# Reciprocal and sigmoid by Exp and Ln on ScalarE, six expert pairs there instead of eight, loads over two queues and a new order

## The chip, the cores and the metric

The kernel runs on all eight cores of one Trainium2 chip, every core on its own batch of 1024 tokens of 128 features (float32); the cores exchange nothing. The metric is the device time in microseconds of the slowest core.

## The reference

`x` passes three blocks, each with a layer norm in front and a residual behind it. Blocks one and three are the same mixture of eight experts with half weight; block two is a recurrent attention.

```
x = x + 0.5 * ffn(layernorm(x))
x = x + attn(layernorm(x))
x = x + 0.5 * ffn(layernorm(x))

ffn(x):  scores = x @ gate_w + gate_b;  comb = the two best scores of a token, 0 elsewhere
         h = relu(x @ w1[e] + b1[e]);   out = sum over e of comb[e] * (h @ w2[e] + b2[e])

attn(x): x_sh = x, one token later
         key, value = x*tm + x_sh*(1 - tm)        (tmk, tmv)
         rec = sigmoid(x*tmr + x_sh*(1 - tmr))
         k, v, r = key @ Wk.T, value @ Wv.T, rec @ Wr.T
         per token:  q = max(u + k, w);  e1 = exp(-w - q);  e2 = exp(u + k - q)
                     a = e1*a + e2*v;  b = e1*b + e2;  wkv = a / b
         out = (wkv * r) @ Wo.T + bo
```

## The kernel before

Each core cuts its 1024 tokens into four units (0 to 3) of 256 tokens, two tiles of 128 each. A unit goes through the first experts (block 0), the attention, and the second experts (block 1). The eight experts are four pairs; pair number j runs from 0 to 31: j = 4*unit + pair for block 0, and 16 more for block 1. All tiles lie in on-chip memory; the matrix products of a pair go into one bank of PSUM.

What sets the order is the table `ORDER`, written by hand: a list of steps `name.number`. Each engine has a program that walks the list and issues, in this order, the steps that it knows. Within an engine nothing overtakes; between engines semaphores wait for the step that makes an input or empties a bank. So a step that stands early on an engine and waits holds up all that stands behind it on this engine.

The steps, by engine:

- TensorE (PE): `up.j` (six products of 128x256, float32 split in a high and a low part, into one of three Z banks), `down.j` (four products into one of two O banks), `yT0`, `yT1`, `y2T` (transposes of the normalised tiles), `score`, `cT`, `bias` (the gate), `kv.u` and `r.u` (key and value, and receptance, into the bank AT), `o.u` (output projection). At the start `keep_busy` issues products of the identity.
- VectorE (DVE): `stat`, `mom`, part of the `norm` steps, `lo` (low part of a transposed tile), `sc`, `best`, `comb` (gate), `xb` (adds bias and residual), `sum.j` (four instructions: O times the gate weight, added to the running sum, L702), `mix_k`, `mix_v`, `mix_r`, `scanB.u` and `scanA.u` (the recurrences b and a, L742), `ev`, `rcp0.u` and `rcp1.u` (reciprocal of b, one tile each, L750), `wkv.0` (L727), `wkvr.u` (wkv times r, L766), `x2.u` (L772, the residual after the attention, from which block 1 of the unit starts).
- ScalarE (ACT): `relu.j` (two instructions, L534), `hi`, `y2`, `cC` (copies out of PSUM), the other `norm` steps, `dec.u` (four instructions: e2 and e1), `tanh.u` (L543), `wa.j` (four instructions, L496: for the pairs in `SCALED` it multiplies O by the gate weight into S, where VectorE has `sum.j` for the others).
- GpSimd (POOL): `rstd` (power of -0.5), `fold.j` and `join.j` (add up S of a `wa` pair), `cs`, `x1b`, `diffP`, `wkvP` (wkv of units 1 to 3, L463).
- SyncE (SP) and ScalarE's queue issue the loads; SP stores the result per tile.

The sigmoid is taken as (tanh(z/2) + 1)/2: the receptance product takes half of Wr, and the constant part, half of each row sum of Wr, is one product at the start (`wrh`, `rsum`, `rsumC`) that L766 adds. `tanh` and `exp` are in the one table set that is loaded (L476). Per unit the attention runs along `y2`, `diff`, `mix`, `kv`, `dec`, `scanB`, `rcp`, `scanA`, `wkv`, `wkvr`, `o`, `x2`; `scanB.u` goes on from the last column of `scanB.(u-1)`.

Of the kernel before, what the change touches and what calls it, by code (L numbers as in the profile page):

```python
# [35 lines left out]
ORDER = """
zero.1 zero.0 stat0.0 mom0.0 rstd0.0 vectors.0 gatew.0 norm0.0 w1hi.0 yT0.0 w1lo.0 hi0.0 lo0.0 up.0 w1hi.1 score0.0
relu.0 w1lo.1 stat0.1 up.1 w1hi.3 mom0.1 w1hi.2 neg0.1 w1lo.3 rstd0.1 relu.1 w1lo.2 up.3 sc0.0 best0.0 up.2 comb0.0
norm0.1 stat0.2 cs0.0 down.0 stat0.3 b2hi.0 mom0.3 relu.3 mom0.2 yT0.1 rstd0.3 wrh.0 cT0.0 b2lo.0 rsum.0 down.1
hi0.1 rsumC.0 neg0.2 cC0.0 lo0.1 relu.2 rstd0.2 norm0.3 bias0.0 up.6 xb0.0 sum.0 score0.1 relu.6 up.5 norm0.2 sc0.1  # L40
down.2 sum.1 relu.5 up.7 best0.1 sum.2 down.3 relu.7 comb0.1 up.4 sum.3 cs0.1 yT0.2 relu.4 down.5 x1b.0 statL.0
hi0.2 cT0.1 momL.0 down.4 lo0.2 cC0.1 rstdL.0 wa.5 up.10 normL.0 score0.2 relu.10 fold.5 up.8 sc0.2 join.5 best0.2
y2T.0 comb0.2 relu.8 bias0.1 down.6 cs0.2 xb0.1 y2.0 sum.4 up.9 up.11 relu.9 sum.6 down.8 relu.11 diff.0 down.7
mix_k.0 wa.8 mix_v.0 yT0.3 mix_r.0 kv.0 hi0.3 sum.7 fold.8 down.9 join.8 dec.0 statL.1 x1b.1 cT0.2 down.10 momL.1
negL.1 lo0.3 rstdL.1 wa.9 scanB.0 up.13 ev.0 tanh.0 rcp1.0 down.11 fold.9 cC0.2 relu.13 rcp0.0 join.9 bias0.2 up.14
normL.1 xb0.2 r.0 relu.14 scanA.0 up.12 sum.10 score0.3 relu.12 y2T.1 up.15 sc0.3 y2.1 wkv.0 down.12 diffP.1 best0.3
wkvr.0 relu.15 comb0.3 mix_k.1 o.0 cs0.3 wa.12 mix_v.1 sum.11 kv.1 fold.12 cT0.3 x2.0 down.13 dec.1 x1b.2 statL.2
stat1.0 join.12 down.14 momL.2 mom1.0 negL.2 neg1.0 cC0.3 mix_r.1 rstd1.0 wa.13 bias0.3 scanB.1 ev.1 tanh.1 down.15
rcp1.1 fold.13 norm1.0 join.13 rcp0.1 yT1.0 r.1 hi1.0 rstdL.2 xb0.3 lo1.0 up.19 scanA.1 normL.2 sum.14 up.16 wkvP.1
relu.19 y2T.2 wkvr.1 score1.0 y2.2 sum.15 up.18 relu.16 diffP.2 o.1 relu.18 mix_v.2 up.17 mix_k.2 x2.1 x1b.3 kv.2  # L50
sc1.0 relu.17 best1.0 stat1.1 down.16 dec.2 comb1.0 mom1.1 cs1.0 statL.3 down.17 neg1.1 mix_r.2 rstd1.1 momL.3 wa.16
cT1.0 scanB.2 ev.2 norm1.1 rcp0.2 fold.16 down.18 cC1.0 join.16 negL.3 tanh.2 yT1.1 rcp1.2 bias1.0 r.2 hi1.1 rstdL.3
lo1.1 up.22 xb1.0 scanA.2 up.20 normL.3 sum.17 wkvP.2 up.21 relu.20 wkvr.2 y2T.3 score1.1 sum.18 y2.3 down.20
relu.21 diffP.3 sc1.1 relu.22 o.2 mix_k.3 best1.1 down.19 mix_v.3 comb1.1 x2.2 kv.3 cs1.1 wa.20 mix_r.3 stat1.2
cT1.1 up.23 dec.3 mom1.2 fold.20 sum.19 down.21 join.20 neg1.2 store.0 cC1.1 scanB.3 rstd1.2 tanh.3 bias1.1 down.22
relu.23 xb1.1 ev.3 sum.21 norm1.2 r.3 yT1.2 rcp1.3 down.23 hi1.2 lo1.2 up.24 sum.22 up.25 relu.24 rcp0.3 score1.2
# [894 lines left out]
```

## Time and profile before

| | |
|---|---|
| median of 3 runs | 93.26 us (93.1 to 95.8) |
| profiled execution | 93.16 us; span of its slowest core (5) 91.3 us |
| busy in the span | PE 79.6, DVE 74.6, ACT 56.5, POOL 38.4 us |

The page shows the slowest core. Busy time counts instructions that run; a matmul's end is modelled, so PE's share is too high. Rows begin with the start and the duration, or with the line, engine and operation; `<-` names the engine and line that ended an idle time.

### The profile page before, as it was taken

The numbers are of one execution on the slowest core, as the hardware profiler recorded it, in microseconds if no ns is written. First come the engines' busy times: TensorE is split into PE (matmuls) and PEld (weight loads), VectorE is DVE, ScalarE is ACT, GpSimd is POOL, SyncE is SP. The second block draws the span as 40 slices with busy tenths as digits, with TensorE's granted clock in tenths as the row PEclk, the third lists the DMA queues.
The fourth block names the chain that finished last, engine by engine and source line by source line (L and its number), as shares of the span: only waits on it lengthen the run. The fifth ranks groups of instructions, "written<-read, shape, count | busy, mean of one in ns | idle before, by whom it ended". The sixth has DMA issues, their size and how long they took to land.

```text
span 91.3 us, 2024 instructions; the slowest of 8 cores (88.6 to 91.3 us)
## 1 busy us (share of the span) xinstructions
PE 79.6 (87%) x582; PEld 73.7 (81%) x582; DVE 74.6 (82%) x296; ACT 56.5 (62%) x159; POOL 38.4 (42%) x90
## 2 busy tenths in 40 slices
...
## 3 DMA queue, kind: packets, MB, share of 16 engines
q1 hardware_dynamic: 2688, 2.23, 7.9%
...
q8 instruction: 5, 0.08, 0.4%
...
## 4 chain that ended last, share of the span: by engine, by line
DVE 30%; PE 29%; issue 15%; POOL 13%; ACT 5%; DMA 5%; DVEq 0%; POOLq 0%
DVE OUT L702 13%; PE O L879 9%; DMA pack<-packed 5%; PE Z L853 5%; PE Z L857 4%; PE Z L854 4%; POOL XA L445 3%; POOL fold L431 3%; PE TR L818 2%; POOL rstd_L L410 2%; DVE X L702 2%; DVE comb L666 2%; DVE XB L677 2%; POOL X1B L450 1%; ACT y_hi L519 1%
## 5 line engine op out<-in xcount | busy, mean ns | idle before, releaser
L879 PE MATMUL O<-w_f,H 128*128 128x128 f32 x252 | 34.3, 282 | 2.7 <-ACT S L496 1.5
L879 PEld LDWEIGHTS O<-w_f,H 128*128 128x128 f32 x252 | 31.3, 195 | 4.4 <-issue 4.3
L534 ACT ACTIVATE H<-Z,pack 128x256 f32<-128x256 f32 x64 | 26.4, 477 | 11.7 <-PE Z L857 11.7
L853 PE MATMUL Z<-y_hi,w_hi 128*128 128x256 f32 x64 | 20.8, 325 | 0.3 <-ACT y_hi L519 0.2
L857 PE MATMUL Z<-y_lo,w_hi 128*128 128x256 f32 x64 | 19.4, 303 | 0.0
L854 PE MATMUL Z<-y_hi,w_lo 128*128 128x256 f32 x64 | 18.8, 294 | 0.0
L853 PEld LDWEIGHTS Z<-y_hi,w_hi 128*128 128x128 f32 x64 | 13.1, 204 | 1.1 <-ACT y_hi L519 1.1
L857 PEld LDWEIGHTS Z<-y_lo,w_hi 128*128 128x128 f32 x64 | 13.1, 204 | 0.6 <-DVE y_lo L631 0.5
L854 PEld LDWEIGHTS Z<-y_hi,w_lo 128*128 128x128 f32 x64 | 13.1, 205 | 0.0
L702 DVE SCALAR_TENSOR_TENSOR OUT<-O,comb,OUT 128x128 f32<-128x128 f32 x42 | 12.6, 344 | 0.6
L702 DVE SCALAR_TENSOR_TENSOR X<-O,comb,X 128x128 f32<-128x128 f32 x36 | 10.2, 342 | 0.2
L496 ACT ACTIVATE S<-O,comb 128x128 f32<-128x128 f32 x32 | 9.1, 373 | 1.9 <-DVE comb L666 1.8
L423 POOL CAST comb_split<-comb 128x32 fp32r<-128x32 f32 x8 | 1.8, 226 | 16.6 <-DVE comb L666 16.6
L431 POOL TENSOR_TENSOR fold<-S 128x256 f32<-128x256 f32 x8 | 6.0, 750 | 5.7 <-ACT S L496 5.5
L519 ACT ACTIVATE y_hi<-TR 128x256 fp32r<-128x256 f32 x8 | 3.1, 384 | 7.0 <-PE TR L818 7.0
L750 DVE RECIPROCAL rcp<-B_ 128x128 f32<-128x128 f32 x8 | 7.2, 928 | 0.0
L410 POOL TENSOR_TENSOR rstd<-var_eps,minus_half 128x2 f32<-128x2 f32 x8 | 6.2, 774 | 0.7
L818 PE MATMUL TR<-ident,Y 128*128 128x128 f32 x16 | 3.3, 286 | 3.0 <-DVE Y L623 2.4
L800 PE MATMUL O<-ident 128*128 128x128 f32 x20 | 4.3, 382 | 1.7 <-POOL ident L394 1.6
L598 DVE BATCH_NORM_STATS2 st<-X 128x6 f32<-128x128 f32 x16 | 3.7, 280 | 2.2 <-DMA X<-x 2.2
L800 PEld LDWEIGHTS O<-ident 128*128 128x128 f32 x20 | 3.9, 287 | 1.9 <-POOL ident L394 1.6
L818 PEld LDWEIGHTS TR<-ident,Y 128*128 128x128 f32 x16 | 1.8, 140 | 4.0 <-DVE Y L623 2.8
...
## 6 DMA issues: line engine op xcount, KB each, us to landing
...
```

What stands on the lines that cost most here:

```text
L410: nc.gpsimd.tensor_tensor(rstd[k][:, here(u)], var_eps[k][:, here(u)], minus_half[:], ALU.pow).then_inc(rstd_made[k], 1)
L431: nc.gpsimd.tensor_tensor(fold[:, n % S_RING], S[:, n % S_RING, 0:UNIT], S[:, n % S_RING, UNIT:2 * UNIT], ALU.add).then_inc(fold_made, 1)
L496: last = nc.scalar.activation(S[:, n % S_RING, at:at + P], o_bank(j)[:, at:at + P], ACT.Copy, scale=comb[f][:, u * TILES + c, e:e + 1])
L534: last = nc.scalar.activation(h_slot(j)[:, toks(k)], z_bank(j)[:, toks(k)], ACT.Relu, bias=b1_col[:, e:e + 1])
L702: nc.vector.scalar_tensor_tensor(out=dst[:, t], in0=out_bank(j, c)[:, k * UNIT + c * P:k * UNIT + (c + 1) * P], scalar=comb[f][:, t, e:e + ...
L750: nc.vector.reciprocal(rcp[:, n], B_[:, n]).then_inc(rcp_made, 1)
L800: nc.tensor.matmul(O[0][:, 0:P], ident[:], ident[:], start=True, stop=True)
L818: last = nc.tensor.transpose(TR[:, c * P:(c + 1) * P], Y[k][:, n], ident[:])
L853: nc.tensor.matmul(z, w1_hi[:, e], y_hi[f][:, toks(u)], start=True, stop=False)
L854: nc.tensor.matmul(z, w1_lo[:, e], y_hi[f][:, toks(u)], start=False, stop=False)
L857: last = nc.tensor.matmul(z, w1_hi[:, e], y_lo[f][:, toks(u)], start=False, stop=True)
L879: last = nc.tensor.matmul(out_bank(j, c)[:, at:at + P], h_slot(j)[:, at:at + P], w2_f[:, PAIR * p + k], start=True, stop=True)
```

## The change

The reciprocal of b becomes exp(-ln(b)): `lnB.u` and `rcp.u` on ScalarE, each over the 256 tokens of the unit, in place of the two VectorE instructions. The sigmoid becomes exp(-ln(1 + exp(-z))): `sgE.u`, `sgL.u`, `sgX.u` on ScalarE in place of `tanh.u`; with it the halved Wr, its row sum and the addition in `wkvr` go. One table set that has both functions is loaded once, by a written instruction.

`SCALED` now lists experts, not pairs, so that half a pair could be listed; all that is listed are whole pairs. ScalarE has the pairs 5, 8, 9, 12, 16 and 20; 13 and 24, which were there too, are on VectorE.

The first pair of w1 is issued by ScalarE as its first instruction, ahead of the table load, pack and the x of units 1 and 2; w2 comes in two parts. On VectorE `vectors.0` stands behind `norm0.0`. On TensorE each step waits first for its bank and then for its inputs. `FILL` and `RSTD_ON_ACT` are empty.

```diff
-SCALED = (((), (1,), (0, 1), (0, 1)), ((0,), (0,), (0,), ()))
+SYNC_LOADS = ('x.0', 'w1.11', 'w1.23', 'w2.01', 'w2.23', 'x.3', 'att')
+ACT_LOADS = ('w1.00', 'pack', 'x.1', 'x.2', 'b2')
+SCALED = (((), (2, 3), (0, 1, 2, 3), (0, 1)), ((0, 1), (0, 1), (), ()))
...
-            act.wait_ge(zeroed, 1)
-            nc.scalar.activation(table_out[:], table_in[:], ACT.Exp)
-            act.dma_start(pack[:], packed).then_inc(pack_in, 16)
-            load(act, 1)
...
+            load(act, ACT_LOADS[0])
+            nc.scalar.preload_act_table_set("natural_log_exp_and_others")
+            for what in ACT_LOADS[1:]:
+                load(act, what)
...
-            def receptance(u):
+            def sigmoid_exp(u):
                 act.wait_ge(mix_made["r"], nth("mix_r", u))
-                nc.scalar.activation(rec[:, toks(u)], mixed_in["r"][:, toks(u)], ACT.Tanh, scale=0.5).then_inc(rec_made, 1)
+                nc.scalar.activation(rec_log[:, toks(u)], mixed_in["r"][:, toks(u)], ACT.Exp, scale=-1.0).then_inc(rec_exp_made, 1)
+            def sigmoid_log(u):
...
+                nc.scalar.activation(rec_log[:, toks(u)], rec_log[:, toks(u)], ACT.Ln, bias=one_col[:, 0:1]).then_inc(rec_log_made, 1)
+            def sigmoid(u):
+                act.wait_ge(rec_log_made, nth("sgL", u))
+                nc.scalar.activation(rec[:, toks(u)], rec_log[:, toks(u)], ACT.Exp, scale=-1.0).then_inc(rec_made, 1)
+            def denominator_log(u):
+                act.wait_ge(b_made, nth("scanB", u))
+                nc.scalar.activation(log_b[:, toks(u)], B_[:, toks(u)], ACT.Ln).then_inc(log_b_made, 1)
+            def reciprocal(u):
+                act.wait_ge(log_b_made, nth("lnB", u))
+                nc.scalar.activation(rcp[:, toks(u)], log_b[:, toks(u)], ACT.Exp, scale=-1.0).then_inc(rcp_made, 1)
...
-            def reciprocal(k):
-                def step(u):
-                    dve.wait_ge(b_made, nth("scanB", u))
-                    n = slice(u * UNIT + k * P, u * UNIT + (k + 1) * P)
-                    nc.vector.reciprocal(rcp[:, n], B_[:, n]).then_inc(rcp_made, 1)
...
-                nc.vector.scalar_tensor_tensor(out=wkvr[:, toks(u)], in0=AT_K, scalar=r_half_sum[:, 0:1], in1=wkv[:, toks(u)],
-                                               op0=ALU.add, op1=ALU.mult).then_inc(wkvr_made, 1)
+                nc.vector.tensor_tensor(wkvr[:, toks(u)], AT_K, wkv[:, toks(u)], ALU.mult).then_inc(wkvr_made, 1)
```

Of the table `ORDER` one line before, and the line now that has the same place in the attention of unit 0:

```diff
-negL.1 lo0.3 rstdL.1 wa.9 scanB.0 up.13 ev.0 tanh.0 rcp1.0 down.11 fold.9 cC0.2 relu.13 rcp0.0 join.9 bias0.2 up.14
+x1b.1 cT0.2 wa.9 up.15 rstdL.1 scanB.0 up.13 ev.0 lnB.0 scanA.0 sgX.0 rcp.0 r.0 cC0.2 relu.15 wkv.0 bias0.2 fold.9
```

What this does to the engines shows at three places. In a row stand the line, the operation and the tiles.

VectorE, the attention of unit 0, from `scanB.0` (B_) to `wkvr.0`, before:

```order
L742 SCALAR_TENSOR_TENSOR B_<-e1,e2 128x256
L733 TENSOR_TENSOR ev<-AT,e2 128x256
L750 RECIPROCAL rcp<-B_ 128x128 x2
L677 TENSOR_TENSOR XB0<-SM,XA0 128x256
L742 SCALAR_TENSOR_TENSOR A_<-e1,ev 128x256
L702 SCALAR_TENSOR_TENSOR X1<-O0,comb0,XB0 128x128 x2
L702 SCALAR_TENSOR_TENSOR X1<-O0,comb0,X1 128x128 x2
L643 SCALAR_TENSOR_TENSOR sc_part0<-SM,half_bias 128x16
L646 SCALAR_TENSOR_TENSOR sc0<-SM,sc_part0 128x2x8
L727 TENSOR_TENSOR wkv<-A_,rcp 128x256
L654 MAX best0<-sc0 128x8 x2
L766 SCALAR_TENSOR_TENSOR wkvr<-AT,r_half_sum,wkv 128x256
```

and now, up to `x2.0` and the `xb0.2` behind it:

```order
L828 SCALAR_TENSOR_TENSOR B_<-e1,e2 128x256
L819 TENSOR_TENSOR ev<-AT,e2 128x256
L828 SCALAR_TENSOR_TENSOR A_<-e1,ev 128x256
L813 TENSOR_TENSOR wkv<-A_,rcp 128x256
L835 TENSOR_TENSOR wkvr<-AT,wkv 128x256
L699 TENSOR_SCALAR neg_mean_L<-mv_L 128x2
L840 TENSOR_TENSOR X2<-TR,X1B 128x256
L762 TENSOR_TENSOR XB0<-SM,XA0 128x256
```

The reciprocals are gone, and the other work that stood between the two scans and `wkvr` (`xb0.2`, a pair of sums, a gate score) now stands behind it.

ScalarE, the same place, from `dec.0` (e2, e1) on, before:

```order
L551 ACTIVATE e2<-AT,w_minus_u 128x256
L552 ACTIVATE e1<-AT,u_minus_w 128x256
L554 ACTIVATE e2<-e2 128x256
L556 ACTIVATE e1<-e1,neg_2w 128x256
L496 ACTIVATE S<-O1,comb0 128x128 x4
L543 ACTIVATE mixed_r<-mixed_r 128x256
L525 ACTIVATE combT0<-SM 128x128
L534 ACTIVATE H<-Z0,pack 128x256 x2
```

and now, with `sgE.0` and `sgL.0` (rec_log) ahead and `lnB.0`, `sgX.0`, `rcp.0` behind:

```order
L592 ACTIVATE rec_log<-mixed_r 128x256
L598 ACTIVATE rec_log<-rec_log,one_col 128x256
L634 ACTIVATE e2<-AT,w_minus_u 128x256
L635 ACTIVATE e1<-AT,u_minus_w 128x256
L637 ACTIVATE e2<-e2 128x256
L639 ACTIVATE e1<-e1,neg_2w 128x256
L544 ACTIVATE S<-O1,comb0 128x128 x4
L607 ACTIVATE log_b<-B_ 128x256
L602 ACTIVATE mixed_r<-rec_log 128x256
L611 ACTIVATE rcp<-log_b 128x256
L573 ACTIVATE combT0<-SM 128x128
L582 ACTIVATE H<-Z2,pack 128x256 x2
```

Five activations stand where one stood, three of them between the scan of b and the next relu.

VectorE, the last unit, from the sums ahead of `x2.3` (X2) to `lo1.3` (y_lo1), before:

```order
L766 SCALAR_TENSOR_TENSOR wkvr<-AT,r_half_sum,wkv 128x256
L702 SCALAR_TENSOR_TENSOR OUT<-O0,comb1,OUT 128x128 x4
L772 TENSOR_TENSOR X2<-TR,X1B 128x256
L598 BN_STATS st_1<-X2 128x6 x2
L607 BN_AGGR mv_1<-st_1 128x2 x2
L677 TENSOR_TENSOR XB1<-SM,XA1 128x256
L702 SCALAR_TENSOR_TENSOR OUT<-O1,comb1,XB1 128x128 x2
L702 SCALAR_TENSOR_TENSOR OUT<-O1,comb1,OUT 128x128 x2
L623 TENSOR_SCALAR Y_1<-X2,mv_1,rstd_1 128x128 x2
L702 SCALAR_TENSOR_TENSOR OUT<-O0,comb1,OUT 128x128 x4
L631 TENSOR_TENSOR y_lo1<-TR,y_hi1 128x256
```

and now:

```order
L840 TENSOR_TENSOR X2<-TR,X1B 128x256
L751 MATCH_REPLACE comb1<-best1,sc1 128x10 x2
L683 BN_STATS st_1<-X2 128x6 x2
L692 BN_AGGR mv_1<-st_1 128x2 x2
L788 SCALAR_TENSOR_TENSOR OUT<-O1,comb1,OUT 128x128 x4
L708 TENSOR_SCALAR Y_1<-X2,mv_1,rstd_1 128x128 x2
L762 TENSOR_TENSOR XB1<-SM,X2 128x256
L716 TENSOR_TENSOR y_lo1<-TR,y_hi1 128x256
```

`sum.23` has moved from ahead of `x2.3` to behind it, and all sums of unit 2 (24 to 27) now stand behind `lo1.3`, where only 27 stood.

## Rows read from the trace of the kernel before

**Rows 1.** The page's head and its part 1: busy us, share, instructions.

```profile
span 91.3 us, 2024 instructions; the slowest of 8 cores (88.6 to 91.3 us)
PE 79.6 (87%) x582; PEld 73.7 (81%) x582; DVE 74.6 (82%) x296; ACT 56.5 (62%) x159; POOL 38.4 (42%) x90
```

**Rows 2.** The cores view: span and mean granted TensorE clock.

```profile
core 1: 88.7 us, clock 1.000
core 5: 91.3 us, clock 0.955
```

**Rows 3.** Busy time by stage, core 5; the first line names the columns.

```profile
core 5: us, PE busy (x) PEld busy (x) DVE busy (x) ACT busy (x) POOL busy (x), PEclk, DMA share, GB/s
8.00:28.00 20.00, 20.00 (x146) 19.86 (x146) 14.98 (x76) 12.91 (x36) 7.77 (x19) 0.83 0.14 48
28.00:72.00 44.00, 40.94 (x308) 37.01 (x307) 42.73 (x150) 34.45 (x99) 23.28 (x45) 1.00 0.01 4
72.00:91.30 19.30, 13.51 (x109) 12.39 (x107) 14.14 (x58) 6.51 (x19) 3.98 (x9) 0.96 0.08 23
```

**Rows 4.** Groups by line and shape: busy us, mean ns, idle before and its releaser.

```profile
L750 DVE RECIPROCAL rcp<-B_ 128x128 f32<-128x128 f32 x8 | 7.2, 928 | 0.0
L766 DVE SCALAR_TENSOR_TENSOR wkvr<-AT,r_half_sum,wkv 128x256 f32<-128x256 f32 x4 | 1.9, 476 | 0.0
L733 DVE TENSOR_TENSOR ev<-AT,e 128x256 f32<-128x256 f32 x4 | 1.6, 400 | 0.0
L742 DVE TENSOR_TENSOR_SCAN A_<-e,A_,ev 128x256 f32<-128x256 f32 x3 | 2.1, 710 | 0.0
L496 ACT ACTIVATE S<-O,comb 128x128 f32<-128x128 f32 x32 | 9.1, 373 | 1.9 <-DVE comb L666 1.8
L534 ACT ACTIVATE H<-Z,pack 128x256 f32<-128x256 f32 x64 | 26.4, 477 | 11.7 <-PE Z L857 11.7
L543 ACT ACTIVATE mixed_r<-mixed_r 128x256 f32<-128x256 f32 x4 | 1.7, 428 | 0.0
L554 ACT ACTIVATE e<-e 128x256 f32<-128x256 f32 x4 | 1.7, 415 | 0.0
L556 ACT ACTIVATE e<-e,neg_2w 128x256 f32<-128x256 f32 x4 | 2.0, 503 | 0.0
L463 POOL TENSOR_TENSOR wkv<-A_,rcp 128x256 f32<-128x256 f32 x3 | 2.2, 738 | 5.2 <-DVE A_ L742 5.2
```

**Rows 5.** VectorE's timeline, unit 0: start us, duration us.

```profile
34.51 1.75 DVE L750 RECIPROCAL rcp<-B_ 128x128 f32<-128x128 f32 x2
36.22 0.43 DVE L677 TENSOR_TENSOR XB<-SM,XA 128x256 f32<-128x256 f32 x1
...
39.02 0.48 DVE L766 SCALAR_TENSOR_TENSOR wkvr<-AT,r_half_sum,wkv 128x256 f32<-128x256 f32 x1
```

**Rows 6.** VectorE's timeline: a pair of sums, and the last unit.

```profile
60.13 1.12 DVE L702 SCALAR_TENSOR_TENSOR OUT<-O,comb,OUT 128x128 f32<-128x128 f32 x4
61.16 0.17 DVE L643 SCALAR_TENSOR_TENSOR sc_part<-SM,half_bias 128x16 f32<-128x16 f32 x1
...
74.51 0.41 DVE L772 TENSOR_TENSOR X<-TR,X1B 128x256 f32<-128x256 f32 x1
...
88.60 0.73 DVE L702 SCALAR_TENSOR_TENSOR OUT<-AT,comb,OUT 128x128 f32<-128x128 f32 x2
```

**Rows 7.** The timeline of the start, core 5.

```profile
1.06 0.42 ACTq L477 DMA_DIRECT2D pack<-packed  x1
...
5.39 0.16 DVE L580 TENSOR_TENSOR u_minus_w<-pack 128x1 f32<-128x1 f32 x1 [1.45 <-DMA pack<-packed]
...
5.88 0.60 DVE L623 TENSOR_SCALAR Y<-X,mv,rstd 128x128 f32<-128x128 f32 x2
```

**Rows 8.** The same norm step on core 1.

```profile
5.03 0.60 DVE L623 TENSOR_SCALAR Y<-X,mv,rstd 128x128 f32<-128x128 f32 x2 [0.41 <-POOL rstd L410]
```

**Rows 9.** TensorE's timeline, the last transpose of block 1.

```profile
78.35 0.44 PE L818 MATMUL TR<-ident,Y 128*128 128x128 f32 x2 [1.47 <-DVE Y L623]
```

More of the change, by code:

```diff
@@ L36 @@
 ORDER = """
[L37 to L41, printed above, removed]
@@ L47 @@
[L47 to L51, printed above, removed]
@@ L52 @@
[L52 to L56, printed above, removed]
@@ L57 @@
-relu.25 down.24 scanA.3 sc1.2 wkvP.3 up.27 best1.2 comb1.2 up.26 wkvr.3 cs1.2 wa.24 sum.23 o.3 cT1.2 relu.26 fold.24
-x2.3 store.1 down.25 cC1.2 stat1.3 relu.27 join.24 mom1.3 bias1.2 down.26 rstd1.3 xb1.2 sum.25 norm1.3 sum.26 yT1.3
-down.27 hi1.3 lo1.3 score1.3 up.28 sc1.3 best1.3 up.29 comb1.3 relu.28 sum.27 cs1.3 up.30 relu.29 cT1.3 down.28
-store.2 cC1.3 relu.30 bias1.3 down.29 xb1.3 sum.28 up.31 relu.31 sum.29 down.30 sum.30 down.31 sum.31 store.3
+zero.1 zero.0 stat0.0 mom0.0 rstd0.0 gatew.0 w1hi.0 norm0.0 w1lo.0 yT0.0 vectors.0 hi0.0 lo0.0 w1hi.1 up.0 w1lo.1
@@ new lines @@
+yT1.0 statL.2 down.13 best0.3 momL.2 comb0.3 cs0.3 hi1.0 ev.1 wa.12 rstdL.2 lo1.0 scanB.1 up.16 sgX.1 scanA.1
+score1.0 lnB.1 relu.16 r.1 negL.2 fold.12 sc1.0 up.19 best1.0 rcp.1 comb1.0 normL.2 wkvP.1 cT0.3 down.16 cC0.3
+join.12 wkvr.1 bias0.3 o.1 wa.16 cs1.0 xb0.3 up.17 sum.13 relu.19 up.18 fold.16 x2.1 relu.17 down.14 join.16 stat1.1
+relu.18 mom1.1 y2T.2 rstd1.1 down.15 sum.14 y2.2 cT1.0 neg1.1 sum.15 down.17 cC1.0 diffP.2 norm1.1 bias1.0 mix_r.2
+down.18 mix_v.2 sgE.2 mix_k.2 sgL.2 yT1.1 x1b.3 statL.3 kv.2 hi1.1 xb1.0 sgX.2 momL.3 lo1.1 rstdL.3 sum.17 dec.2
```

254 lines of the change are left out of this document (158 added, 96 removed).

## The prediction, made before the changed kernel ran

> **What bounds the kernel now.** I read the page's busy times first [rows 1]: TensorE 87%, VectorE 82%, ScalarE 62% of a span of 91.3 us. Such shares mix stages, so the busy time by stage comes next [rows 3]. The reader is to see three stages there. From 8 to 28 us TensorE is busy all the time (20.00 of 20.00) and VectorE is not (14.98). From 28 to 72 us VectorE is the full one: 42.73 of 44.00 us, with TensorE at 40.94 (modelled ends, so less in truth) and ScalarE at 34.45. From 72 us on nobody is full: one unit alone is left and the steps wait for one another. A saving on VectorE is therefore worth its time in the middle stage, nothing in the first, and in the last only what stands on the chain of the last unit.
>
> The cores view gives the second thing [rows 2]: core 5, the slowest, took 91.3 us at a granted clock of 0.955, core 1 88.7 us at 1.000. The difference is made early. In [rows 3] the clock is 0.83 from 8 to 28 us and 1.00 in the middle. On core 5 the first norm began at 5.88 us, held up by small steps that had waited for `pack` until 5.39 [rows 7]; on core 1 it began at 5.03 and waited for `rstd`, not for a load [rows 8]. So up to 2.6 us of the measured time are a late start and a lower clock on one core.
>
> The profiled execution took 93.16 us, 1.86 us more than its span, and is 0.10 us under the median of 93.26. The sum is made against 93.16.
>
> **The change, part by part.**
>
> *Reciprocals off VectorE.* The two instructions of a unit begin at 34.51 and the next row at 36.22 [rows 5]: 1.71 us, four times, 6.8 us. (The busy time in [rows 4], 8 x 928 ns = 7.4, counts overlaps.) All of it lies at or after 34 us, where VectorE is full.
>
> *`wkvr` without an addition.* 476 ns against 400 ns for a plain product that reads the same bank (`ev`) [rows 4]: 0.3 us over four units. The halved Wr and its sum go too, but in the first stage, under TensorE's full row: nothing.
>
> *Two more pairs on VectorE.* A pair of sums starts at 60.13, the next row at 61.16 [rows 6]: 1.03 us, twice, 2.1 us more. Net, VectorE loses 6.8 + 0.3 - 2.1 = 5.0 us.
>
> *Work moved behind `x2.3`.* The end hangs on `x2.3`, from which the last unit of experts begins. `sum.23` (1.03) and `comb1.2` (some 0.3: two matches, small ones like the 0.17 in [rows 6]) move behind it, and of the two new pairs one, 24, is behind it as well. So VectorE's queue ahead of `x2.3` shrinks by 6.8 + 0.3 - 1.03 + 1.03 + 0.3 = 7.4 us; what is behind it grows by 2.4 us. From `x2.3` to the end of the last sum it is 74.51 to 89.33, 14.8 us [rows 6], of which seven pairs of sums are 7.2 us. VectorE was busy 14.14 of the last 17.3 us before the end of its work [rows 3], and TensorE stood 1.47 us ahead of the last transpose because of `norm1.3` [rows 9], which two pairs of sums preceded. Now only `sum.23` does. I take it that the 2.4 us go into those holes but for 0.3 us (bounds 0, if all fits, and 1.5).
>
> *ScalarE's new work.* Per unit three exponentials and two logarithms for one tanh. The trace of before has no Ln; the nearest rows are Exp with constant factors, 415 ns, and with a bias column, 503 ns [rows 4]. I take these: 4 x 415 + 503 - 428 = 1.73 us, four units 6.9 us, less 8 x 373 ns for the two pairs that leave: +3.9 us on 56.5. If an Ln took twice an Exp it would be 3.3 us more; for less than the plain Exp I see no reason, as no row of this width on ScalarE in [rows 4] is cheaper. In the middle stage ScalarE has 44.0 - 34.45 = 9.6 us of holes [rows 3], and 11.7 us of its waits are for TensorE's `up` [rows 4]. So the work fits, but not everywhere in time: next.
>
> *The wait that comes in.* VectorE never waited for its own reciprocal. Now `wkv` and `wkvr` wait for `lnB` and `rcp` in ScalarE's queue, and for units 1 to 3 for POOL's product (738 ns, [rows 4]); a wait of VectorE there holds up the sums, and through the O banks TensorE. With a hand-over of about 0.1 us each (an estimate from the step between rows in a timeline):
> - Unit 0: behind `scanB` VectorE has only `ev` and `scanA`, 0.40 + 0.71. ScalarE needs Ln, `sgX`, Exp, 3 x 0.415, and 0.3 of hand-overs, and may first have to finish `wa.9` (4 x 373 ns). Wait 0.5 to 1.5, I take 1.0. Then `x2.0` stands right behind `wkvr.0` and needs `o.0`: two products like the transposes of [rows 9], 0.44, and hand-overs: 0.6.
> - Unit 1: cover `scanA` and seven small gate steps, about 1.45; chain Ln 0.415, a `relu` pair that stands between (2 x 477 less overlap, 0.84), Exp 0.415, POOL 0.74, hand-overs 0.3: 2.7. Wait 1.25.
> - Units 2 and 3: cover 0.40 + 0.71 + 1.03 (a pair of sums) and 0.4 of small steps, 2.5 us; chain 1.9 to 2.25. No wait, but 0.3 for `o.3` ahead of `x2.3`.
>
> Together 3.2 us; bounds 1.0 (all of ScalarE early) and 6.0 (units 2 and 3 wait as unit 1 does, and 0.3 more at `o.1`).
>
> A rule of the skill speaks against this part. The Trainium skill, "ScalarE: Activation LUTs", section "What it computes", says to use VectorE's reciprocal instead of ScalarE's function of that name, for its accuracy. By that rule the 6.8 us would stay where they are and the time would be about 93; this case's rows price the same columns at 1.71 us on the full engine and 2 x 415 ns on the other, and the change takes Ln and Exp, not that function.
>
> *Loads.* `vectors` (three small steps, 5.39 to 5.60) goes behind the norm: 0.2 us on core 5. `gatew`, which needs `pack` as well, stays ahead of it, and `pack`, issued at 1.06 before [rows 7], now stands behind 128 KB of w1 in its queue. If it lands in time, core 5 starts like core 1, 0.85 us earlier, and may keep its clock, 2.6 us in all [rows 2]; if it is later still, I lose 0.6. I take -0.9, a third of the gain, since one of eight cores will often still be late. The other loads are wanted later than they land.
>
> By the Trainium skill, "Trainium Kernel Development and Optimization", section "Key Constraints", loads issued from several engines share the same 16 DMA engines and save only issue time. By it this term would be at most one issue, the 0.42 us of [rows 7], and the sum 88.9.
>
> *Sum.* 93.16 - 7.4 + 3.2 + 0.3 - 0.9 = 88.4 us.
>
> **The rivals.**
>
> *Waits short, clock kept.* ScalarE runs ahead of the scans, so the new waits are 1.6, and no core starts late (-2.2): 93.16 - 7.4 + 1.6 + 0.3 - 2.2 = 85.5. For it: the holes of 9.6 us. Against it: five activations in one queue with the relus, and eight cores of which the slowest counts.
>
> *ScalarE's queue eats the gain.* Every unit waits as unit 1 does and again for its `o`: 4 x (1.25 + 0.6) = 7.4. Then 93.16 - 7.4 + 7.4 + 0.3 - 0.9 = 92.6, no change. For it: 0.415 per step only holds if nothing is ahead, and ScalarE's queue can't pass a waiting step. Against it: in units 2 and 3 the order puts a pair of sums between.
>
> *TensorE's clock falls in the middle (slower).* On TensorE `r.0`, `bias0.2` and `o.0` now stand one behind the other, so that TensorE stands while ScalarE and VectorE make `wkvr.0`, some 1.5 us, about the hole of [rows 9]. If the clock is then granted as on core 5 from 8 to 28 us, a stretch costs 20.0 x (1 - 0.83) = 3.4 us [rows 3]. One such fall gives 91.8; from two on it decides: 88.4 + 6.8 = 95.2. Against it: the middle stage of before holds 1.00 with 3 us of holes, though in shorter pieces.
>
> A reload of tables is no rival: ScalarE's program has one load.
>
> **How the numbers follow.** A measurement of this kernel can tell about 2% from no change, 91.4 to 95.1. I give the forecast (86.5 to 90.5) 0.57, short waits 0.23, the eaten gain together with one fall of the clock 0.13, several falls 0.07. The first two are faster: 0.80; the third is within 2%: 0.13; the last slower: 0.07. The time predicted is 88.4. The range goes down to 85.0, just under the first rival (its lower third left out, 0.06), and up to 91.9, taking in one fall of the clock and leaving out most of the eaten gain and all of the last (0.14).
>
> **What would show each step right or wrong.** VectorE's busy time should fall from 74.6 to about 69.7 us, ScalarE's rise to about 60; the groups of Ln and Exp should read 410 to 510 ns; VectorE should show waits for `rcp` or POOL's `wkv` at units 0 and 1 of 1 us each, and none over 0.5 at units 2 and 3; `x2.3` should start some 4 to 5 us earlier than 74.5, and from there to the end it should still be about 15 us. The first norm should begin between 5.0 and 5.9 us on the slowest core. I am wrong if ScalarE has no holes left in the middle, if TensorE is the full engine there (then VectorE's 5 us buy less), or if the clock falls behind `o.0`.

## The result and the profile after

The changed kernel took 96.77 us (median of 4 runs, 96.2 to 99.7) against 93.18 us before: ratio 1.039, interval [1.030, 1.048]. It is slower by 4%, where 88.4 us, faster by 5%, was forecast. In one of the four runs (99.71 us) half of the chip ran at a lower granted clock, as now and then with any kernel here; ratios, and differences in us between kernels, leave such runs out, medians do not.

The page's head and part 1 of the changed kernel, and its cores view:

```profile
span 94.3 us, 2019 instructions; the slowest of 8 cores (90.7 to 94.3 us)
PE 81.9 (87%) x580; PEld 75.4 (80%) x580; DVE 70.3 (74%) x294; ACT 59.8 (63%) x166; POOL 34.8 (37%) x86
```
```profile
core 1: 94.3 us, clock 0.992
core 4: 90.7 us, clock 0.999
```

The work came out as the sum said: VectorE 74.6 to 70.3 us, ScalarE 56.5 to 59.8 [rows 1]. The logarithms take what exponentials take, 0.43 us and with a bias column 0.51 (groups by line, core 1; the exponential `rcp` reads like `log_b`):

```profile
L598 ACT ACTIVATE rec_log<-rec_log,one_col 128x256 f32<-128x256 f32 x4 | 2.0, 506 | 0.2
L607 ACT ACTIVATE log_b<-B_ 128x256 f32<-128x256 f32 x4 | 1.7, 431 | 0.0
```

Busy time by stage of the changed kernel on core 1 answers to [rows 3]. In the middle stage no engine is full any more, VectorE 37.82 of 44.00:

```profile
28.00:72.00 44.00, 39.49 (x297) 35.74 (x296) 37.82 (x150) 37.20 (x108) 23.79 (x48) 1.00 0.02 5
```

Where the time went is read from landmarks on VectorE, on core 1 in both kernels, since its clock was full before [rows 2]. Its timeline before (start us, duration us): the first statistics, `xb0.0`, `x2.0` to `x2.3`, the last sum.

```profile
2.96 0.49 DVE L598 BATCH_NORM_STATS2 st<-X 128x6 f32<-128x128 f32 x2 [2.10 <-DMA X<-x]
...
14.16 0.42 DVE L677 TENSOR_TENSOR XB<-SM,X 128x256 f32<-128x256 f32 x1
...
38.87 0.41 DVE L772 TENSOR_TENSOR X<-TR,X1B 128x256 f32<-128x256 f32 x1
...
48.89 0.41 DVE L772 TENSOR_TENSOR X<-TR,X1B 128x256 f32<-128x256 f32 x1
...
59.99 0.41 DVE L772 TENSOR_TENSOR X<-TR,X1B 128x256 f32<-128x256 f32 x1
...
71.86 0.41 DVE L772 TENSOR_TENSOR X<-TR,X1B 128x256 f32<-128x256 f32 x1
...
85.97 0.73 DVE L702 SCALAR_TENSOR_TENSOR OUT<-AT,comb,OUT 128x128 f32<-128x128 f32 x2
```

The same view of the changed kernel, with the first norm and the statistics of unit 1 besides:

```profile
3.96 0.49 DVE L683 BATCH_NORM_STATS2 st<-X 128x6 f32<-128x128 f32 x2 [3.10 <-DMA X<-x]
...
6.02 0.60 DVE L708 TENSOR_SCALAR Y<-X,mv,rstd 128x128 f32<-128x128 f32 x2 [0.93 <-POOL rstd L454]
...
10.58 0.49 DVE L683 BATCH_NORM_STATS2 st<-X 128x6 f32<-128x128 f32 x2 [2.00 <-DMA X<-x]
...
19.57 0.42 DVE L762 TENSOR_TENSOR XB<-SM,X 128x256 f32<-128x256 f32 x1 [1.75 <-PE SM L942]
...
40.81 0.42 DVE L840 TENSOR_TENSOR X<-TR,X1B 128x256 f32<-128x256 f32 x1 [0.79 <-PE TR L983]
...
75.57 0.42 DVE L840 TENSOR_TENSOR X<-TR,X1B 128x256 f32<-128x256 f32 x1 [0.30 <-PE TR L983]
...
91.65 0.73 DVE L788 SCALAR_TENSOR_TENSOR OUT<-AT,comb,OUT 128x128 f32<-128x128 f32 x2
```

Three stretches follow. **Start** to `xb0.0`: 14.16 to 19.57, 5.4 us lost (core 1 is the worst core here). **Middle**, `xb0.0` to `x2.3`: 57.70 to 56.00, 1.7 us won. **Tail**, `x2.3` to the end of the last sum: 14.84 to 16.81 us, 2.0 lost. Together 5.7 us, the difference of the two spans of core 1 (88.7, 94.3). The time of a run is that of its slowest core, and before that was core 5, whose `xb0.0` came at 16.82. From it to core 1 now the start lost 2.75 us, and the whole 3.05 (spans 91.3 and 94.3). On cores at full clock middle and tail repeat within 0.05 us in each kernel, so a few tenths can be read there that the run times can't tell.

In the middle VectorE has 6.7 us less to do and stands idle 5.0 us more. Stretch and busy times on core 1, columns as in [rows 3], before and changed:

```profile
14.16:71.86 57.70, 54.33 (x421) 50.05 (x419) 54.55 (x205) 43.58 (x126) 29.40 (x59) 1.00 0.01 4
```
```profile
19.57:75.57 56.00, 51.16 (x390) 46.66 (x389) 47.83 (x192) 45.19 (x131) 25.82 (x52) 1.00 0.02 4
```

### The profile page after: what moved, and what is told of

The parts are those of the page before. It is cut to its first block and busy times, and to the rows that moved or that the text cites. A ratio compares the mean times of both kernels' runs of the same rounds, so it can differ in the third digit from the quotient of the medians.

```text
span 94.3 us, 2019 instructions; the slowest of 8 cores (90.7 to 94.3 us)
## 1 busy us (share of the span) xinstructions
PE 81.9 (87%) x580; PEld 75.4 (80%) x580; DVE 70.3 (74%) x294; ACT 59.8 (63%) x166; POOL 34.8 (37%) x86
## 5 line engine op out<-in xcount | busy, mean ns | idle before, releaser
L957 PE MATMUL O<-w_f,H 128*128 128x128 f32 x252 | 35.4, 287 | 1.0 <-DVE X L788 0.5
L957 PEld LDWEIGHTS O<-w_f,H 128*128 128x128 f32 x252 | 32.2, 200 | 2.3 <-DVE X L788 1.1
L788 DVE SCALAR_TENSOR_TENSOR OUT<-O,comb,OUT 128x128 f32<-128x128 f32 x46 | 13.7, 344 | 1.1 <-PE O L957 0.4
L788 DVE SCALAR_TENSOR_TENSOR X<-O,comb,X 128x128 f32<-128x128 f32 x40 | 11.4, 343 | 0.6 <-DVE X L788 0.5
L544 ACT ACTIVATE S<-O,comb 128x128 f32<-128x128 f32 x24 | 6.8, 373 | 2.0 <-PE O L957 1.5
L869 PE MATMUL O<-ident 128*128 128x128 f32 x20 | 5.4, 444 | 2.1 <-POOL ident L436 1.6
L869 PEld LDWEIGHTS O<-ident 128*128 128x128 f32 x20 | 4.6, 327 | 2.5 <-POOL ident L436 1.6
L481 POOL TENSOR_TENSOR fold<-S 128x256 f32<-128x256 f32 x6 | 4.7, 779 | 3.3 <-ACT S L544 3.3
L716 DVE TENSOR_TENSOR y_lo<-TR,y_hi 128x256 fp32r<-128x256 f32 x8 | 3.3, 415 | 3.3 <-ACT y_hi L567 3.3
L452 POOL TENSOR_SCALAR var_eps<-mv 128x2 f32<-128x2 f32 x8 | 1.8, 223 | 9.1 <-DVE mv L692 8.9
## 6 DMA issues: line engine op xcount, KB each, us to landing
pack<-packed ACTq DMA_DIRECT2D x1, 78.5 KB, 3.3
```

What stands on the lines that cost most here:

```text
L481: nc.gpsimd.tensor_tensor(fold[:, n % S_RING], S[:, n % S_RING, 0:UNIT], S[:, n % S_RING, UNIT:2 * UNIT], ALU.add).then_inc(fold_made, 1)
L544: last = nc.scalar.activation(S[:, n % S_RING, at:at + P], o_bank(j)[:, at:at + P], ACT.Copy, scale=comb[f][:, u * TILES + c, e:e + 1])
L788: nc.vector.scalar_tensor_tensor(out=dst[:, t], in0=out_bank(j, c)[:, k * UNIT + c * P:k * UNIT + (c + 1) * P], scalar=comb[f][:, t, e:e + ...
L869: nc.tensor.matmul(bank[:, 0:P], ident[:], ident[:], start=True, stop=True)
L957: last = nc.tensor.matmul(out_bank(j, c)[:, at:at + P], h_slot(j)[:, at:at + P], w2_f[:, PAIR * p + k], start=True, stop=True)
```

## The experiments

All names below are steps of the order table. Where a run starts from "the changed kernel with the old loads", that is the first one.

**The loads.**

```diff
-SYNC_LOADS = ('x.0', 'w1.11', 'w1.23', 'w2.01', 'w2.23', 'x.3', 'att')
-ACT_LOADS = ('w1.00', 'pack', 'x.1', 'x.2', 'b2')
+SYNC_LOADS = ('x.0', 'w1.00', 'w1.11', 'w1.23', 'w2.03', 'x.2', 'x.3', 'att')
+ACT_LOADS = ('pack', 'x.1', 'b2')
```


> The changed kernel with the loads of before: same queues, same order of loads. Theory L (the loads cost the time): in the changed kernel's trace the first tile landed at 3.96 us instead of 2.96 and the tokens of unit 1 at 10.58, and xb0.0 began at 15.9 to 19.6 us on the cores instead of 14.2. If this is the cause, xb0.0 goes back to about 14.5 us on every core and the time falls by 2 to 4 us, to 92.5 to 94.5. Theory O (the new order and the work on ScalarE cost it): the start goes back, but the time stays within 1 us of 96.8, since the stages behind it wait anyway.

The second run gave the kernel before the new loads (w1's first pair at the head of ScalarE's queue, x.2 there too, w2 in two parts).

> The kernel before with the loads of the changed one (first pair of w1 at the head of ScalarE's queue, pack and two parts of x behind it, w2 in two parts), all else as before. Theory L: the first tile lands about 1 us later, the norm of unit 0 begins at about 6.0 us, and the time rises by 1.5 to 4 us, to 94.7 to 97. Theory O: within 1 us of 93.2.

The third moved only `w1.00` of the changed kernel back to SP.

> The changed kernel (96.8 us) with one load moved back: the first 128 KB of w1 are issued by SP behind x.0 again, and ScalarE's queue begins with pack; x.2 stays on ScalarE's queue and w2 in two parts. Theory: the w1 load ahead of pack and x.1 is what makes the start late (first tile, pack, x.1 of unit 1): back to 93.8 to 94.3. Rival: x.2 and the split w2 are what cost, as more transfers are in flight beside the first tile: 95.5 or more.

Measured: 93.80 us, 1.010 [1.002, 1.018] of before; 95.30, 1.026 [1.017, 1.035]; 94.37, 1.008 [1.003, 1.013]. So the new loads cost some 2.4 us on the old kernel and 2.7 on the new one (1.039 against 1.010), and putting back the one load at the head of ScalarE's queue wins nearly all of it back (1.008). ScalarE and its DMA queue (ACTq) in the first microseconds, core 1, before:

```profile
0.72 1.28 ACT L476 ACT_TABLE_LOAD   x1 [0.72 <-PEq L943]
1.06 0.42 ACTq L477 DMA_DIRECT2D pack<-packed  x1
```

and changed:

```profile
0.72 0.44 ACTq L399 DMA_DIRECT2D w_f<-w  x1
1.20 1.28 ACT L526 ACT_TABLE_LOAD   x1 [1.20 <-PEq L1018]
1.23 0.47 ACTq L401 DMA_DIRECT2D pack<-packed  x1
```

SP issues `x.0` at 0.73 in every kernel. Before, nothing went out beside it until 1.06, since the table load stood ahead of `pack`, and the first statistics began at 2.90 to 3.22 us on the eight cores. With 128 KB of w1 issued at the same moment they began at 3.79 to 4.63 (second run: 3.89 to 4.85), and `x.1`, now behind w1 and `pack`, was waited for until 10.58 on core 1 (8.53 with the old loads), which held up unit 1's norm on ScalarE and the relus behind it.

TensorE's pace hangs on the first tile as well. Until its first real products TensorE multiplies the identity (`keep_busy`). Before, on core 1, these products run without a stop; in the changed kernel they stop to wait for the first statistics (start us, duration us, core 1, before and changed):

```profile
1.61 4.23 PE L800 MATMUL O<-ident 128*128 128x128 f32 x18 [1.61 <-POOL ident L394]
```
```profile
4.59 2.24 PE L869 MATMUL O<-ident 128*128 128x128 f32 x8 [0.47 <-DVE st L683]
```

Behind that, on five of the eight cores (1, 2, 5, 6, 7), the `up` products start 0.21 us apart until some 14 to 17.5 us; on cores 3 and 4 they are 0.12 apart from 8.6 on, on core 0 from 10.7. The changed kernel, core 1 and then core 3:

```profile
13.25 0.41 PE L930 MATMUL Z<-y_hi,w_hi 128*128 128x256 f32 x1
13.47 0.41 PE L931 MATMUL Z<-y_hi,w_lo 128*128 128x256 f32 x1
```
```profile
11.50 0.28 PE L930 MATMUL Z<-y_hi,w_hi 128*128 128x256 f32 x1
11.62 0.28 PE L931 MATMUL Z<-y_hi,w_lo 128*128 128x256 f32 x1
```

The slow pace is that of core 5, where the granted clock reads 0.50 from 10 to 14 us, the lower of TensorE's two levels (1.2 GHz); on the other four the clock's row reads 1.00 all the same. Before, one core kept this pace (core 5, which had stood 0.94 us for its late norm, until some 14.7 us), with the old loads in the new order two (cores 5 and 7, until some 14). In each of the three profiles the slowest core is one of them. That the stop is the cause is not shown: core 1 with the old loads stops for 0.49 us and is quick from 8.6 on.

**Arithmetic without the order, order without the arithmetic.** The changed kernel's steps in the order, pairs and loads of before, with lnB and rcp in the places of the two reciprocals, sgE, sgL and sgX in that of tanh; and the changed kernel with the reciprocal on VectorE:

```diff
-"lnB": denominator_log, "rcp": reciprocal,            (ScalarE)
+"rcp": reciprocal,                                    (VectorE, 256 columns)
```


> Only the arithmetic changed: the kernel before, its loads, its order and its eight pairs on ScalarE, with Ln and Exp on ScalarE at the places where the reciprocals and tanh stood (three activations at tanh's place, Ln at that of the first reciprocal, Exp at that of the second). As first forecast, VectorE's 7.1 us in the full middle stage are worth most of themselves: 86.5 to 89. If ScalarE's queue eats it (its 23 more activations, in order with the relus and the 9.1 us for eight pairs), 92 to 95.

> The changed kernel with the reciprocal back on VectorE, one instruction of 256 columns per unit at the place in VectorE's order where rcp stands in the table (behind scanA); sigmoid, loads and order as changed. If VectorE is still what the middle waits for, its 6.8 us come back: 101 to 104. If the chain Ln, Exp on ScalarE is what the middle waits for, the time stays or falls: 95 to 97.

Measured: 97.98 us, 1.053 [1.040, 1.066]; and 104.65 (102.9 to 105.6), 7.0 more than the changed kernel. Neither half pays alone: in the old order the steps on ScalarE make the middle 60.6 us and more in place of 57.7, and in the new order reciprocals on VectorE make it 63.0 and more in place of 56.0 (in part by the clock, which averages 0.93 to 0.98 on the eight cores). In the second run TensorE stands 5.6 us for `wkvr`, in the changed kernel 0.8 (waits of TensorE, core 3; us in total, times, longest):

```profile
PE TR L986 <- DVE wkvr L838: 5.6, 3, 2.3
```

**Is it the new wait, or ScalarE's queue?** First `wkv` was made from the decay `e2`, made long before, with ScalarE's work kept; then four of ScalarE's five new steps were left out as well.

```diff
-    dve.wait_ge(rcp_made, nth("rcp", u))
-    nc.vector.tensor_tensor(wkv..., A_..., rcp..., ALU.mult)
+    dve.wait_ge(e2_made, nth("dec", u))
+    nc.vector.tensor_tensor(wkv..., A_..., e2..., ALU.mult)      # and the same on POOL
```


> The changed kernel with the loads of before (93.8 us), in which wkv is A times the decay e2 (made long before) in place of A times rcp: ScalarE still computes the logarithm and the reciprocal of every unit at the same place, but nobody waits for them. The output is therefore wrong in its attention part. Theory: the new chain on ScalarE is what VectorE's idle time between x b0.0 and x2.3 hangs on (8.2 us there against 3.2 us before); then 2 to 4 us come back, about 91. Rival: the idle time belongs to other waits that the new order made (the score and bias products, POOL's joins, ScalarE's upper halves), and the rows named rcp and wkv add to 0.8 us; then under 1 us comes back, 93 or more.

> The changed kernel with the loads of before (93.8 us) with four of ScalarE's five new instructions of each unit left out: no sgE, sgL, lnB, rcp; sgX is one exponential of mix r, and wkv is A times the decay. The output's attention part is therefore wrong. ScalarE has 16 instructions or about 7.2 us less; the order of all else is kept. Theory: ScalarE's queue (not the wait for rcp by name, which the run without it showed to be free) holds VectorE and TensorE up in the middle: from xb0.0 to x2.3 it takes 53.5 us or less in place of 56.0, and the time is 91.5 or less. Rival: the order itself, that is which steps TensorE and VectorE have to pass in turn, sets those 56.0 us: they stay above 55.3, and the time above 93.

Measured: 1.007 [1.003, 1.011] and 1.010 [1.004, 1.015] of before, like the 1.010 without the edit; from `xb0.0` to `x2.3` 55.95 and 55.79 us in place of 56.0. ScalarE's busy time fell by 5.4 us in the second and bought 0.2. Both named theories fell: neither the wait for `rcp` nor ScalarE's queue holds the middle up. The waits for `o.0` (0.8 us) and for POOL's `wkv` (0.6) stood in both runs as without the edit, so what these cost is not shown. What stays in the waits of the second run (VectorE, then TensorE, core 3, 15 to 72 us) are hand-overs of other steps:

```profile
DVE XB L760 <- PE SM L940: 1.2, 2, 0.9
...
DVE XB L760 <- POOL XA L498: 0.8, 2, 0.6
```
```profile
PE TR L890 <- ACT Y L558: 2.0, 2, 1.5
PE TR L981 <- DVE wkvr L833: 1.0, 2, 0.7
```

**Was VectorE the bound at all?** The kernel before, with its eight reciprocals left out and nothing put in their place:

```diff
-rcp1.0 ... rcp0.0 ... rcp1.1 ... rcp0.1 ... (all eight)
-    wkv = A_ * rcp
+    wkv = A_ * e2
```


> The kernel before, its order, loads and tanh, with the eight reciprocals left out and wkv made of A times the decay (the attention part of the output is therefore wrong): 6.8 us less on VectorE, and nothing added on any engine. Theory of the prediction: VectorE was the full engine in the middle, so nearly all of it comes back: x2.3 51 to 52 us behind xb0.0 in place of 57.7, time 87 to 88. Rival: behind VectorE stood a chain over TensorE, ScalarE and POOL, which is nearly as long, so that only a part comes back whatever takes the reciprocals' place: x2.3 53.5 us or more behind xb0.0, time 89.5 to 92.

Measured: 93.59 us, 0.995 [0.985, 1.005] of before. This run decides on the first step of the forecast. VectorE's timeline, core 6 (span 88.1 us):

```profile
14.24 0.42 DVE L676 TENSOR_TENSOR XB<-SM,X 128x256 f32<-128x256 f32 x1
...
38.94 0.41 DVE L771 TENSOR_TENSOR X<-TR,X1B 128x256 f32<-128x256 f32 x1
...
48.90 0.41 DVE L771 TENSOR_TENSOR X<-TR,X1B 128x256 f32<-128x256 f32 x1
...
59.99 0.41 DVE L771 TENSOR_TENSOR X<-TR,X1B 128x256 f32<-128x256 f32 x1
...
71.50 0.42 DVE L771 TENSOR_TENSOR X<-TR,X1B 128x256 f32<-128x256 f32 x1
```

`x2.0`, `x2.1` and `x2.2` stand where they stood, to 0.1 us; only `x2.3` comes 0.4 earlier. VectorE's waits from 14 to 72 us, before (core 1) and without reciprocals (core 6):

```profile
DVE Y_L L623 <- POOL rstd_L L410: 0.8, 1, 0.8
```
```profile
DVE XB L676 <- POOL XA L444: 3.1, 2, 1.6
DVE y_lo L630 <- ACT y_hi L518: 2.7, 2, 1.8
DVE Y_L L622 <- POOL rstd_L L409: 0.8, 1, 0.8
```

VectorE is busy 36.7 us in place of 42.6 from 28 to 72 us, 5.9 less, and waits 5.8 more, for POOL's `XA` and ScalarE's upper half. The reciprocals had lain in time that VectorE would have spent waiting. So it is in the old order; whether some other order could cash them in, no run shows.

Next, in the new order, the 16 instructions of the sums 14, 15, 18 and 19 work on one column:

```diff
+    W = 1 if j in (14, 15, 18, 19) else P
-    out=dst[:, t], ...
+    out=dst[:, t, 0:W], ...
```


> The changed kernel with the loads of before (93.8 us), where the sixteen instructions of the sums 14, 15, 18 and 19 work on one column in place of 128 (the output is therefore wrong); their place and their waits are kept. VectorE loses some 3.4 us between xb0.3 and x2.2. Theory: VectorE's work still sets the pace there, its waits being small change: from xb0.3 to x2.2 it takes 12.0 to 12.8 us in place of 15.3, time 90.5 to 91.5. Rival: in the new order TensorE's and ScalarE's turn-taking (products, norm, transposes) sets it, and VectorE waits for what it no longer works: 14.3 us or more, time 93 or more.

Measured: 93.33 us, 1.000 [0.994, 1.006]. VectorE's busy time between `xb0.3` and `x2.2` fell from 14.82 to 12.85, 2.0 us and not 3.4, since an instruction of one column still takes some 0.13 us (an estimate: 4.1 us of sums less 2.0, over 16); the stretch fell from 15.29 to 14.76. A quarter of the work came back, so the rival holds here too.

**Is it TensorE, then?** 32 matmuls of the `up` products left out, in three kernels:

```diff
-    nc.tensor.matmul(z, w1_lo[:, e], y_hi..., start=False, stop=False)
+    if not 8 <= j < 24:
+        nc.tensor.matmul(z, w1_lo[:, e], y_hi..., start=False, stop=False)
```


> The kernel before, with one of the three products of each expert (upper half of the input by the lower half of w1) left out for the pairs 8 to 23, so the output is a little less exact: 32 matmuls of 0.117 us, 3.7 us less on TensorE between some 22 and 66 us; nothing else is changed. Theory: TensorE is what the middle hangs on, and VectorE, busy 42.7 of 44 us, stands right behind it; so 0.8 to 1.8 us come back and then VectorE binds: 91.7 to 92.7. Rival (hand-overs between the engines set the pace, no engine's work): 93.2 or more.

> The kernel before without its reciprocals (wkv is made of A times the decay; 93.6 alone), and with the same 32 products left out: VectorE and TensorE are both relieved. Theory: two engines were nearly full at once, so that only both together give time: 3 to 4.5 us, 89 to 90.6, and x2.3 stands 53.5 to 54.5 us behind xb0.0 in place of 57.3. Rival (hand-overs): 92.5 or more.

> The changed kernel with the loads of before (93.8 us), and the same 32 products left out. Theory: with VectorE's work gone TensorE is what the new order hangs on too, and nearly all of the 3.7 us come back: 90.3 to 91.5, from xb0.0 to x2.3 52.5 to 53.8 in place of 56.0. Rival (TensorE waits for the others' turns in the new order, 4.5 us in its row of 44): the waits grow by what the products leave, 93 or more.

Measured: 93.11, 0.997 [0.993, 1.002]; 92.79, 0.993 [0.987, 0.998]; 94.89, 1.020 [1.014, 1.026]. From `xb0.0` to `x2.3` it is 57.5 and 57.1 us in place of 57.7, and 56.2 in the new order. With some 6.5 us less in VectorE's busy row and 32 products, 3.7 us, less on TensorE at once, 0.6 us of the middle come back. The theory fell. What is left is a chain of hand-overs between engines; this is read from the trace, no run tested it. The chain of waits of the kernel before, core 1 (start, us, engine, what), shows where it runs through unit 1:

```profile
28.30 0.83 POOL fold L431
...
29.21 0.73 POOL XA L445
...
30.88 0.73 POOL rstd_L L410
...
42.87 0.73 POOL XA L445
...
45.53 0.49 ACT Y_L L512
```

From 28.3 to 45.2 us 10.9 us of it are POOL's, an engine with a share of 42% [rows 1], and behind them come ScalarE's norm, then TensorE and ScalarE in turn. From 55 to 72 us most pieces are VectorE's, one of them a reciprocal at 67.66, which fits the 0.4 us that `x2.3` came earlier without them. In the run with both engines relieved the chain has the same links at the same times:

```profile
28.16 0.87 POOL fold L430
...
45.19 0.49 ACT Y_L L511
```

That POOL's steps are what should be shortened is read from the chain; it was not tried.

**The order of start, middle and tail.** The old order up to `xb0.0`; pair 24 back on ScalarE; the sigmoid's first steps behind the decay; sum 23 ahead of `x2.3`; three of these together; sum 24 ahead of `lo1.3`.

```diff
 e7:  -up.4 ... bias0.0 up.5 norm0.2 xb0.0      +bias0.0 up.4 xb0.0 up.5      (with all else up to xb0.0 as before)
 e6:  -lo1.3 sum.24                             +cC1.2 wa.24 relu.26 fold.24 ... norm1.3 join.24
 e10: -sgE.u ... sgL.u ... dec.u                +dec.u sgE.u sgL.u            (and wa.9 behind rcp.0)
 e11: -up.26 sum.23                             +sum.22 sum.23 ... x2.3
 e15: -lo1.3 sum.24                             +sum.24 lo1.3                 (with e7; e12 is e7, e10 and e11)
```

> The changed kernel with the loads of before (93.8 us), and with the order of before up to the first xb0.0 (bias0.0 ahead of up.4 on TensorE, vectors ahead of gatew, w1hi and w1lo in the old order; only the number of one pair differs). Theory: the new order of the start costs the 1.5 us by which xb0.0 comes later than before on the undisturbed core, and all that follows hangs on it: 92.3. Rival: what is gained at xb0.0 is waited out again by the next bank of TensorE's, so that the first stage stays full on TensorE: 93.5 or more.

> The changed kernel with the loads of before (93.8 us), and pair 24 back on ScalarE and POOL as before (one pair of sums, 1.03 us, leaves VectorE behind x2.3). Theory: behind x2.3 VectorE is what the end waits for, so that each pair of sums there costs its full time: 92.8, and from x2.3 to the end of the last sum 15.8 in place of 16.8 us. Rival, as predicted: the tail has holes that the sums fall into, and something else (the chain of norm, scores and up products, or ScalarE) made it longer: 93.6 or more, and the stretch stays at 16.5 or over.

> The changed kernel with the loads of before (93.8 us); on ScalarE the sigmoid's steps sgE and sgL stand behind the four decay steps of their unit in place of ahead of them, and in unit 0 the four scaled copies wa.9 behind rcp. Theory: in unit 0 VectorE's scan waited 0.57 us for the decay behind the sigmoid's two steps, and wkvr and o for sgX and rcp behind wa.9; so 0.6 to 1.2 us come back there: x2.0 20.3 us behind xb0.0 in place of 21.2, time 92.8 to 93.2. Rival: the wait moves on to the next step in the queue (wa.9 now late for TensorE's banks): x2.3 stays 56.0 behind xb0.0, time 93.6 or more.

> The changed kernel with the loads of before (93.8 us), and the sums of pair 23 moved back ahead of x2.3 (behind sum.22), as they stood before the change. Theory: behind x2.3 the end waits for VectorE's work alone, so the stretch from x2.3 to the end of the last sum falls from 16.8 to 15.8, while x2.3 comes 0.2 to 0.9 later (o.3 is ready only some 0.3 us behind VectorE's queue): time 93.0 to 93.6. Rival: behind x2.3 the end waits for the last unit's norm, scores and up products; then the stretch stays at 16.4 or over, and the time is 94.0 or more.

> Everything together: the changed kernel with the loads of before, the start order of before (93.6 alone), the decay steps first, and sum 23 ahead of x2.3. If each of the three gives what its theory says (0.2 to 1.0, 0.6 to 1.2, 0.2 to 0.8), the time is 91.5 to 92.8, below the 93.5 of before. If the gains of the middle and of the tail are waited out again at the next step, it is 93.3 or more.

> The changed kernel with the loads and the start order of before (93.6 us), and the sums of pair 24 ahead of lo1.3, where VectorE waits 0.68 us for ScalarE's upper half, in place of behind it. Theory: from lo1.3 to the end VectorE is never idle for long, and three pairs of sums more than before stand there; so that stretch falls from 12.2 to 11.2 while lo1.3 comes 0.4 to 0.5 later: time 93.0. Rival: lo1.3 being late makes the scores and the up products of the last unit late by as much, and VectorE waits for them: 93.6 or more.

Measured, in this sequence: 93.57, 1.005 [1.001, 1.010]; 98.41 (96.5 to 99.8, no interval); 97.96, 1.034 [1.013, 1.054]; 95.76, 1.017 [1.002, 1.031]; 97.86, 1.042 [1.029, 1.054]; 93.60, 1.010 [0.999, 1.021]. Only the old start can have helped: on the four quickest cores `xb0.0` comes at 14.7 in place of 14.9 to 15.7, but the slowest (cores 1 and 2, 16.55 and 17.55) still begin at TensorE's lower pace, and the median falls by 0.2 us, within the intervals. The others show how tightly the order is coupled. Sum 23 ahead of `x2.3`, 1.03 us of work, made `x2.3` 1.4 us later and the tail 0.3 shorter. Decay first made the middle 58.0 in place of 56.0, and 59.5 or more on the six cores whose granted clock fell in it. Sum 24 ahead of `lo1.3` left 12.2 us from `lo1.3` to the end, though VectorE has 9.9 us of work there in place of 10.8. With pair 24 on ScalarE the tail grew to 18.4, as `xb1.2`, which stands ahead of `lo1.3`, had to wait for the join. What these steps wait for in turn was not followed further. No run beat the kernel before: the only ones under it leave work out.

## Why the prediction was wrong

**The step that failed** is the first one: "From 28 to 72 us VectorE is the full one", and hence "A saving on VectorE is therefore worth its time in the middle stage". The -7.4 us rested on it. VectorE's share of 42.73 of 44.00 [rows 3] is right, but the run without reciprocals shows that they are worth 0.4 us from `xb0.0` to `x2.3`, for 6.3 us less in VectorE's busy row (74.9 to 68.6), and in the time nothing that can be told from zero. The reading is also what the Trainium skill, "Perfetto Trace Analysis", section "Identifying the Most-Contended Engine", asks for: optimise first the engine with the highest occupancy. The run without reciprocals does not agree, with its 0.995. A full row says that an engine is never found idle, not that others wait for it. TensorE's waits of the kernel before would have hinted at it (core 1, 14.16 to 71.86 us; these are the ones of its products for VectorE, 0.6 us together; its weight loads have 0.6 more):

```profile
PE TR L818 <- DVE OUT L702: 0.3, 1, 0.3
...
PE O L879 <- DVE X L702: 0.3, 1, 0.3
```

**How much each term missed**, slowest core against slowest core: the start was to win 0.9 us and lost 2.75, the middle was to win 4.2 and won 1.7, the tail was to lose 0.3 and lost 2.0. The misses, 3.65, 2.5 and 1.7 us, make up the 7.8 between the forecast and the profiled run (96.22). By size the loads come first; but with the old loads there is no gain either (1.010), since the middle wins only 1.7 us and the tail loses 2.0.

**The new waits, +3.2 us.** The size was near: with the old loads the rows for `rcp`, `r.0`, `o.0`, POOL's `wkv` and `o.3` add to 2.0 us (0.15, 0.16, 0.79, 0.63 and 0.30), within the bounds of 1 and 6. Only the first of them was taken away in a run, and that gave nothing; what the others cost is open.

**The loads, -0.9 us.** The sign was wrong: +2.7. I looked at when `pack` lands and not at what goes out beside `x.0`. The bound of +0.6 was for `pack` alone. The first norm, expected at 5.0 to 5.9 us on the slowest core, began at 6.02. And where I took one late core in eight, five began at TensorE's lower pace. By the Trainium skill, "Trainium Kernel Development and Optimization", section "Key Constraints", loads from several engines share the 16 DMA engines and save only issue time. The trace agrees that nothing more was saved: with the shared start the first tile was about 1 us later (3.79 to 4.63 against 2.90 to 3.22).

**The tail, +0.3 us.** It was +2.0, above the bound of 1.5. I counted VectorE's work that moved behind `x2.3` and not TensorE's. The tail by engines (us, then PE, PEld, DVE, ACT, POOL), before and changed, core 1:

```profile
71.86:86.70 14.84, 11.29 (x89) 10.41 (x89) 11.88 (x47) 4.94 (x14) 2.46 (x6) 1.00 0.06 19
```
```profile
75.57:92.38 16.81, 14.13 (x116) 13.23 (x114) 14.21 (x58) 6.46 (x18) 1.80 (x6) 1.00 0.06 17
```

27 matmuls more, 2.8 us, stand there beside VectorE's 2.3. All of the loss lies behind `lo1.3`: from there to the end it was 10.1 us and is 12.2. That moving VectorE's sums alone gave 0.3 at most, and left these 12.2 as they were, speaks for TensorE's part; a run with its products moved back was not made.

**The rivals.** "ScalarE's queue eats the gain" gave 92.6, and with the old order something like it happened (97.98), but in the changed kernel it is not the cause: ScalarE's steps left out gave nothing. Nearest, and alone in saying slower, was the rival of TensorE's clock with two falls, 95.2; that is luck, as the clock did not fall in the middle, which takes 55.95 to 56.00 us on all eight cores. Its price, 3.4 us a fall, was too high as well. Before, cores 2 and 6, whose clock fell in the tail (0.981 on average), need 16.4 us for it against 14.8, and decay first shows 59.5 against 58.0: 1.5 us a fall. The rival that was missing is that VectorE's time was cover.

**What held.** The price of the steps on ScalarE (0.43 and 0.51 us), the busy times of VectorE and ScalarE within 0.6 us, and that ScalarE could take them in the new order. The Trainium skill, "ScalarE: Activation LUTs", section "What it computes", says to use VectorE's reciprocal, for accuracy; the prediction weighed this by VectorE's time. In the old order that time is free, as the run without it shows, and the new arithmetic, of which moving it is a part, cost some 5 us (1.053); in the new order VectorE's reciprocal cost 7.0 us.
